# Turned attention tile interleaved by four blocks instead of two

**Trace summary.** How to read it: one execution, slowest core, us unless ns; L and a number is a source line. 1 busy time by engine, 2 the same in 40 slices (tenths; PEclk the granted TensorE clock), 3 DMA queues, 4 the chain that set the end, 5 groups by cost and what they waited for, 6 DMA issues and landing times.

```text
span 2630.8 us, 37178 instructions
## 1 busy us (share of the span) xinstructions
PE 2305.1 (88%) x10052; PEld 1939.6 (74%) x10052; DVE 2178.9 (83%) x5558; ACT 1813.3 (69%) x1265; POOL 1194.5 (45%) x2952
## 2 busy tenths in 40 slices
PE   6879999999999999999976999989599999999834
PEld 3458887888888888887765878868487788878734
DVE  6498888888988888888715999988899999988983
ACT  3677777777787777777129777768478777877630
POOL 0134444444444444445003565545455555665452
PEclk9989999999999999999988999989799999999977
DMA  4247777777777777876792777757377767776644
GB/s 155 74 125 184 192 186 204 211 187 188 193 205 201 186 193 192 212 206 175 191 293 87 194 201 209 202 143 191 104 197 209 204 177 196 192 194 182 173 107 104
DMA packets 710707, 474.85 MB, mean 180 GB/s; under 512 B 556256, under 2 KB 627488, under 8 KB 693984
## 3 DMA queue, kind: packets, MB, share of 16 engines
q1 hardware_dynamic: 710368, 471.43, 66.8%
HBM read 305.63 MB, written 165.68 MB: 179 GB/s over the span
## 4 chain that ended last, share of the span: by engine, by line
issue 36%; POOLq 17%; DVE 16%; PE 13%; SPq 5%; POOL 5%; DMA 4%; DVEq 4%
POOLq L492 17%; PE psA L661 9%; DMA AT<-t_s 4%; DVEq L834 4%; SPq L374 3%; DVE M L924 3%; DVE cand L931 3%; DVE E L1136 2%; DVE E L1008 2%; POOL thr L526 2%; PE psR L642 2%; DVE M L1125 2%; SPq L385 1%; PE psL L618 1%; PE psL L619 1%
## 5 line engine op out<-in xcount | busy, mean ns | idle before, releaser
L661 PE MATMUL psA<-XA,AT 128*128 128x256 f32 x4096 | 953.4, 393 | 183.0 <-DMA AT<-t_s 183.0
L661 PEld LDWEIGHTS psA<-XA,AT 128*128 128x128 f32 x4096 | 827.5, 203 | 294.6 <-DMA AT<-t_s 199.9
L642 PE MATMUL psR<-XB,adj 128*128 128x257 f32 (+1 forms) x4096 | 912.4, 380 | 0.0
L642 PEld LDWEIGHTS psR<-XB,adj 128*128 128x128 f32 x4096 | 778.2, 190 | 116.0 <-DMA adj<-adj_dram 0.3
L761 ACT ACTIVATE sink<-E,thr 128x4096 uint8<-128x4096 f32 x192 | 712.2, 3709 | 215.8 <-DVE thr L909 109.7
L768 ACT ACTIVATE sink<-E,thr 128x4096 uint8<-128x4096 f32 x192 | 712.3, 3710 | 15.0 <-issue 0.4
L1136 DVE TENSOR_SCALAR_CACHE_REDUCE E<-psL 128x1024 f32<-128x1024 f32 x256 | 309.1, 1220 | 115.4 <-PE psL L619 104.5
L931 DVE MAX8 cand<-M 128x8 f32<-128x256 f32 x1040 | 352.2, 411 | 4.9 <-issue 0.2
L806 ACT ACTIVATE E<-E,negmax 128x4096 f32<-128x4096 f32 x64 | 237.0, 3704 | 159.6 <-DVE negmax L1189 159.6
L924 DVE SCALAR_TENSOR_TENSOR M<-E,thr 128x2048 f32<-128x2048 f32 x130 | 305.5, 2351 | 28.4 <-POOL thr L530 23.1
L618 PE MATMUL psL<-K,qt 128*128 128x512 f32 x512 | 229.8, 449 | 91.1 <-DVE E L1136 69.9
(11 more groups left out here) (175 smaller groups left out, 1977.5 us busy)
## 6 DMA issues: line engine op xcount, KB each, us to landing
adj<-adj_dram SPq DMA_DIRECT2D x512, 256.0 KB, 8.6
t_s<-M SPq DMA_DIRECT2D x512, 256.0 KB, 4.1
AT<-t_s SPq DMA_DIRECT2D x512, 256.0 KB, 6.2
qt<-q_s SPq DMA_DIRECT2D x64, 128.0 KB, 9.5
XB<-x_dram SPq DMA_DIRECT2D x4, 1024.0 KB, 9.8
zf<-x_s SPq DMA_DIRECT2D x32, 128.0 KB, 9.6
y_s<-y_t SPq DMA_DIRECT2D x32, 128.0 KB, 9.6
z_s<-z_t SPq DMA_DIRECT2D x32, 128.0 KB, 1.9
```

Of the source, the lines that this page charges most:

```text
L642: last = nc.tensor.matmul(psR[:, 0:w], adj[:, j % RING, k * P:(k + 1) * P], XB[:, jt, 0:w], start=False, stop=(jt == NT - 1))
L661: last = nc.tensor.matmul(psA[:, 0:D], lhs[:, h, j // 2, j % 2], XA[:, jt, 0:D], start=(jt == 0), stop=(jt == NT - 1))
```

**Timings so far.**

- time, median of 3 runs: 2645.26 us
- the profiled execution's own time: 2632.61 us
- its span: 2630.8 us
- TensorE matmul busy: 2305.1 us (88%)
- TensorE weight load busy: 1939.6 us (74%)
- VectorE busy: 2178.9 us (83%)
- ScalarE busy: 1813.3 us (69%)
- GpSimd busy: 1194.5 us (45%)
- DMA packets under 512 bytes: 556256 of 710707
- mean granted TensorE clock: 0.949

**Computes.**

```python
h = jnp.maximum(_layernorm(x, axis=-1), 0.0)
R = S + jnp.eye(N); R = R / R.sum(-1, keepdims=True)      # S: adj
for n in range(2):
    A = _top_p_attention(Xa, W1, W2, W3)                  # (4096, 4096)
    Xf = R @ Xf
    Xa = A @ Xa
    Z = Z + Xf @ U1[n].T + Xa @ U2[n].T
out = x + layernorm(h + Z) * ln_g + ln_b
```

**Patch.** Within a half tile, M held the elements of two neighbouring blocks side by side, so that a transposed block is written with a step of 8 bytes, and each store moves pieces of 64 elements (256 bytes). After the change four blocks lie side by side: the step is 16 bytes, in M and in AT, whose weights are read at the same step, and a piece has 128 elements (512 bytes). Sizes, counts of instructions and the load are the same.

```diff
+    MIX = 4
...
-        t_s = scratch("t_s", (2, 2, P // 4, 4, CH // 2, 4, 64))
+        t_s = scratch("t_s", (2, 2, P // 4, 4, CH // MIX, 4, 32 * MIX))
...
                 for b in range(4):
                     sp.dma_start(t_s[G % 2, h, :, :, :, b, :].rearrange("c a j x -> c (a j) x"),
-                                 M[32 * b:32 * b + 32, h * HALF:(h + 1) * HALF].rearrange("c (j x) -> c j x", x=64)
+                                 M[32 * b:32 * b + 32, h * HALF:(h + 1) * HALF].rearrange("c (j x) -> c j x", x=32 * MIX)
                                  ).then_inc(m_stored[h], 16)
...
-            lhs = AT[:, :].rearrange("p (h i m j) -> p h i j m", h=2, i=CH // 2, j=2)
+            lhs = AT[:, :].rearrange("p (h i m j) -> p h i j m", h=2, i=CH // MIX, j=MIX)
...
-                    last = nc.tensor.matmul(psA[:, 0:D], lhs[:, h, j // 2, j % 2], XA[:, jt, 0:D],
+                    last = nc.tensor.matmul(psA[:, 0:D], lhs[:, h, j // MIX, j % MIX], XA[:, jt, 0:D],
...
-            turned_to = M[:, :].rearrange("p (h a i r j) -> p h i j a r", h=2, a=4, i=CH // 2, j=2)
+            turned_to = M[:, :].rearrange("p (h a i r j) -> p h i j a r", h=2, a=4, i=CH // MIX, j=MIX)
...
                 V.transpose(turned_to[:, h], E[G % 3][:, h * HALF:(h + 1) * HALF].rearrange(
-                    "p (i j a r) -> p i j a r", i=CH // 2, j=2, a=4)).then_inc(turned, 1)
+                    "p (i j a r) -> p i j a r", i=CH // MIX, j=MIX, a=4)).then_inc(turned, 1)
```

**Effect.** The kernel now needs 5.1% more time.

The changed kernel takes 2776.88 us (median of 4 runs, 2773.75 to 2783.38), the kernel before 2644.0 us in the same comparison: a ratio of 1.0513, 95% interval 1.0477 to 1.055, so 133 us slower. The profiled execution's span is 2772.0 us, against 2630.8 us.

The account below looks back on a forecast made before the run. TensorE in the first step and VectorE in the second were taken as the limit, in a ring with the turned tile's stores and loads. 2645 + 110 + 20 - 70 = about 2700 us, 8 in 10 between 2565 and 2840.

Parts of the forecast that it names:

- A transpose would take 1.5 to 2 times as long, about 1.7 us more: VectorE's transpose writing at 16-byte steps: each element costs its own fetch, 1.5 to 2 times 2310 ns, about +1.7 us each.
- The 64 transposes of the second step lie on its limiting engine, +110 us: Second step, VectorE busy 1024 of 1130 us: its 64 longer transposes were to add 110 us.
- The first step has slack on VectorE, +20 us: First step, TensorE busy 955 of 1000 us: VectorE's 133 us of slack were to leave only +20 us.
- the ring with TensorE: TensorE and VectorE take turns as the limit, both in a ring with the turned tile's stores and loads.
- Weight loads grow unseen, so nothing was counted for them: TensorE's turned-tile loads may grow from 203 to 233 ns unseen, counted 0; doubled loads, 700 us, given a small chance.
- Shorter stores give back 70 us: Turned-tile stores with half the pieces land 1.4 us sooner than 4.1; 51 half tiles kept TensorE waiting: about 70 us gained.

**Why the prediction of 2700 us had the right direction and less than half of the loss.**

The main cause of the measured 133 us is VectorE's transpose of the turned tile. Written at steps of 16 bytes instead of 8 it takes 3919 ns instead of 2310, 128 times. With the transposes at 16 bytes and TensorE's weight loads of that tile put back to 8, the layer's first step still grew by 34 us and its second by 73: 107 of the 137 us by which the two grew with the whole change. The other 30 came only with the longer weight loads beside the long transposes. With the loads put back in the second step alone the kernel was 5.3% slower than before, and an added VectorE operation of 1.5 us ahead of each unchanged transpose alone made it 4.9% slower.

*A transpose would take 1.5 to 2 times as long, about 1.7 us more.* Right: 1.70 times, 1.61 us more. The picture behind it, that each element costs a fetch of its own once two no longer share 16 bytes, fits what larger steps did: at 32 bytes the transpose took 3955 ns, hardly more than at 16. The Trainium skill, page "SBUF — State Buffer", section "Specifications (TRN2)", gives lines of 16 bytes that want two hits for full bandwidth. The traces agree: at 8 bytes the transpose took no longer (2310 ns) than VectorE's other operation that writes 2048 elements of M, side by side (2351 ns), and 1.70 times as long at 16.

```profile
L924 DVE SCALAR_TENSOR_TENSOR M<-E,thr 128x2048 f32<-128x2048 f32 x130 | 305.5, 2351 | 28.4 <-POOL thr L530 23.1
```

*The 64 transposes of the second step lie on its limiting engine, +110 us.* The mechanism was right, the size too large: with the transposes long and the weight loads short, the second step grew by 73 us, from 1150.9 to 1223.9, and with the whole change by 78. VectorE was busy 94.7 us more, but lost 16 us of its pauses; its wait for the attention product in this step went from 18.4 to 3.3 us.

*The first step has slack on VectorE, +20 us.* Too small: the step grew by 58.3 us, and by 34 with long transposes and short weight loads. The 133 us of idle VectorE time in the stretch I read were not free. From the first transpose to that of the last tile VectorE was busy 97 us longer, and only 39 of them came out of its pauses. That the rest of the pauses are waits in the ring with TensorE is argued, not shown.

*Weight loads grow unseen, so nothing was counted for them.* Half right. The load went from 203 to 330 ns, over the 233 ns of busy TensorE time per matmul, so it was not unseen: the product's busy time rose from 953.4 to 1064.8 us, 27 ns per matmul. Not all of that is the loads. In the second step the product's matmuls took 464.3 us before, 487.3 with the long transposes and loads at 8 bytes, and 526.7 with both at 16: the loads are 20 of 31 ns per matmul there, and the rest came with a granted clock of 0.92 instead of 0.94. On the path the longer loads cost 5 us in the second step's trace and nothing that the times show, since VectorE sets the pace. In the first step they cost 9 us alone and 24 us on top of the long transposes.

*Shorter stores give back 70 us.* This is the step that failed and spoiled the sum. A third off each store's landing, 4.1 to some 2.7 us, was booked for the 51 half tiles that kept TensorE waiting. It did not come. A store lands 4.1 us after issue in pieces of 256 bytes, 4.0 in pieces of 512 and 4.0 in pieces of 1024. With larger pieces in the second step alone the kernel was 0.34% faster (0.17 to 0.52%), 9 us where this reckoning gives some 45. I had taken the number of pieces for what the landing takes, without a row that said so. Counting TensorE's 183 us of waits as gain may have been a second fault: in the second step VectorE sets the pace, so a shorter wait on TensorE there should be worth little. No run shortens those waits enough to show it; larger pieces took them from 113.7 to 109.0 us.

Without the 70 us the sum would have been 2775 us, next to the 2777 measured. That is luck: the costs were taken as 130 us and the loss was 133, but with 110 in the second step where the transposes cost 73, 20 in the first where they cost 34, and nothing for the weight loads that brought the rest.

The Trainium skill, page "DMA: Bandwidth & Descriptors", section "Specifications", asks for transfers of 512 bytes or more for line rate. For these stores the traces show hardly any gain from it in the landing, 4.1 against 4.0 us, and little in the DMA engines' share of the second step, 0.68 against 0.66. What holds the landing at 4 us no run here separates.

**What to carry to other kernels.**

A layout that makes a transfer's pieces longer changes the step with which the engines write and read the tile, and that price is paid on every element: look first at which engine paces the tile and count the step's cost there. Before a transfer's share of a wait is booked as gain, find a row that says that its duration depends on what is changed, and that the engine that waits is the one that sets the pace. Do not expect costs on two engines of one ring to add: here, in the first step, 34 and 9 us alone were 58 us together.

**What the runs showed of the hardware.**

- VectorE's transposing write of 32-bit data took 2310 ns for 2048 elements a partition at steps of 8 bytes, no longer than its other operation that writes 2048 elements side by side (2351 ns); at 16 bytes it took 3919 ns and at 32 bytes 3955 ns.
- A weight load of 128 x 128 in 32 bits took 203 ns at 8 bytes, 330 ns at 16 and 336 ns at 32, yet loads longer by 127 ns made the matmuls of 256 columns only 20 ns longer each in the second step (487.3 to 526.7 us of busy time for 1984 of them, both at a granted clock of 0.92): most of what a load grew by did not show in the matmuls.
- A 256 KB store to HBM landed (median) after 4.0 to 4.1 us whether its pieces were 256, 512 or 1024 bytes.
